# A fused encoder, router and expert network: the encoder's projection a step earlier, half of the shared expert's jobs behind the routed tiles, and the final sums taken as rows arrive

## The diff under test

In the encoder stage TensorE issues the output projection of group a+1 ahead of the turn (transpose) of group a, so ahead of its wait for the norm. VectorE samples the first norm's input of group a+1 right after the scales of step k, and takes the moments of step k+1 at the end of step k. ScalarE copies the router's logits of a group one step later. The first stage's `LATE` has two groups instead of one.

In both expert stages four shared jobs (`EARLY` = 4) stand ahead of the tiles and four behind them. The gates are computed in job 1. The rows of the second choice are loaded by the SyncE queue, alternating with those of the first, into two weight buffers that the tiles have left, after the last tile's second product. The loads wait for the tiles' stores alone, and the sum of a group waits for that group's two loads and its shared job. In the first expert stage the norms are taken for two groups at a time.

```diff
 TS = GRP
 NTILE = TOK * 2 // TS + NE - 1
 NJOB = NGRP + NTILE
+EARLY = NGRP // 2
 NSLOT = NTILE * TS
 ROW = D + 3
 NSRC = NE * TOK // TS
 NPICK = TOK
-LATE = ((NGRP - 1,), (NGRP - 2, NGRP - 1))
+LATE = ((NGRP - 2, NGRP - 1), (NGRP - 2, NGRP - 1))
...
                 if a < NGRP:
                     at_least(act, T2, a - 1)
                     lanes.apply(act, k, 0, y1[:, a % 2], blk[:, a % 2], blk_done)
+                if 0 <= r:
+                    front.keep_logits(act, r)
                 if 0 <= b < NGRP:
                     at_least(act, x1_done, b - 1)
                     lanes.apply(act, k, GT, psB[:, :].rearrange("q (t d) -> q t d", t=GT), enc[:, b % 2], enc_done)
@@ -1225,11 +1228,9 @@
                     act.copy(blkT[:, a % 2], psT[:, :]).then_inc(blkT_done, 1)
                 if 0 <= c < NGRP:
                     lanes.apply(act, k, 2 * GT, kept.x[:, c], kept.f[:, c, :, 0:D], front.f_done)
+                    front.keep_turned(act, c)
                 if a + 2 < NGRP:
                     turned(a + 2)
-                if 0 <= c < NGRP:
-                    front.keep_turned(act, c)
-                    front.keep_logits(act, c)
 
         @block.vector
         def _(dve):
...
             dve.tensor_copy(kept.f[:, :, :, D], tokens[:, :].rearrange("q (n t) -> q n t", t=GT)).then_inc(fixed_tags, 1)
             dve.memset(kept.f[:, :, :, D + 1], -float(NPICK)).then_inc(fixed_tags, 1)
             dve.wait_ge(fixed_tags, 2)
+            def first_sum(n):
+                dve.wait_ge(o_mm, n + 1)
+                dve.wait_ge(xn_in[n % 3], 16 * (n // 3 + 1))
+                at_least(dve, blk_done, n - 1)
+                dve.tensor_tensor(y1[:, n % 2], psO[:, :].rearrange("q (t d) -> q t d", t=GT), xn[:, n % 3],
+                                  ALU.add).then_inc(y1_done, 1)
+                dve.wait_ge(y1_done, n + 1)
+                lanes.sample(dve, n, 0, y1[:, n % 2])
+
+            def second_sum(n):
+                dve.wait_ge(f_mm, n + 1)
+                lanes.sample(dve, n + 1, GT, psB[:, :].rearrange("q (t d) -> q t d", t=GT))
+
+            def residual(n):
+                dve.wait_ge(enc_done, n + 1)
+                dve.wait_ge(x_in[n], 16)
+                dve.tensor_tensor(kept.x[:, n], enc[:, n % 2], kept.x[:, n], ALU.add).then_inc(x1_done, 1)
+                dve.wait_ge(x1_done, n + 1)
+                lanes.sample(dve, n + 2, 2 * GT, kept.x[:, n])
+
+            first_sum(0)
+            lanes.moments(dve, 0, *lanes_of(0))
             for k in range(NGRP + 3):
                 a, b, c, r = k, k - 1, k - 2, k - 3
                 lo, hi = lanes_of(k)
-                if 0 <= c < NGRP:
-                    dve.wait_ge(enc_done, c + 1)
-                    dve.wait_ge(x_in[c], 16)
-                    dve.tensor_tensor(kept.x[:, c], enc[:, c % 2], kept.x[:, c], ALU.add).then_inc(x1_done, 1)
-                    dve.wait_ge(x1_done, c + 1)
-                    lanes.sample(dve, k, 2 * GT, kept.x[:, c])
-                if a < NGRP:
-                    dve.wait_ge(o_mm, a + 1)
-                    dve.wait_ge(xn_in[a % 3], 16 * (a // 3 + 1))
-                    at_least(dve, blk_done, a - 1)
-                    dve.tensor_tensor(y1[:, a % 2], psO[:, :].rearrange("q (t d) -> q t d", t=GT), xn[:, a % 3],
-                                      ALU.add).then_inc(y1_done, 1)
-                    dve.wait_ge(y1_done, a + 1)
-                    lanes.sample(dve, k, 0, y1[:, a % 2])
-                if 0 <= b < NGRP:
-                    dve.wait_ge(f_mm, b + 1)
-                    lanes.sample(dve, k, GT, psB[:, :].rearrange("q (t d) -> q t d", t=GT))
                 if c < NGRP:
-                    lanes.moments(dve, k, lo, hi)
                     lanes.scales(dve, k, lo, hi, [(blk_done, a - 1), (enc_done, b - 1), (front.f_done, c - 1)])
+                if a + 1 < NGRP:
+                    first_sum(a + 1)
                 if 0 <= r:
                     front.choose(dve, r)
                 if a + 2 < NGRP:
                     divide(a + 2)
+                if 0 <= b < NGRP:
+                    residual(b)
+                if a < NGRP:
+                    second_sum(a)
+                if b < NGRP:
+                    lanes.moments(dve, k + 1, *lanes_of(k + 1))
                 if 0 <= r:
                     front.place(dve, r)
...
             pe.wait_ge(late_in, 80)
             for k in range(NGRP + 3):
                 a, c, r = k, k - 2, k - 3
+                if a + 1 < NGRP:
+                    project(a + 1)
                 if a < NGRP:
                     pe.wait_ge(blk_done, a + 1)
                     at_least(pe, blkT_done, a)
                     for t in range(GT):
                         last = pe.transpose(psT[:, ds(t, P)], blk[:, a % 2, t, :], kept.ident[:, :])
                     last.then_inc(T2, 1)
-                if 0 <= r:
-                    front.rank(pe, r)
-                if a < NGRP:
                     if a == 0:
                         pe.wait_ge(wm_done, 2)
                         pe.wait_ge(stack_in[1], 16 * NPART)
@@ -1350,8 +1362,8 @@
                     for t in range(GT):
                         last = pe.matmul(psB[:, ds(t, P)], blkT[:, a % 2, ds(t, P)], wm[:, :], start=False, stop=(t == GT - 1))
                     last.then_inc(f_mm, 1)
-                if a + 1 < NGRP:
-                    project(a + 1)
+                if 0 <= r:
+                    front.rank(pe, r)
                 if 0 <= c < NGRP:
                     front.turn_rows(pe, c)
                 if a + 2 < NGRP:
...
-        lanes = Lanes(sc, GT, kept.eps)
+        lanes = Lanes(sc, 2 * GT, kept.eps)
         block = ctx.enter_context(nc.Block())
...
+        def is_tile(j):
+            return EARLY <= j < EARLY + NTILE
+
+        def tile_of(j):
+            return j - EARLY
+
+        def group_of(j):
+            return j if j < EARLY else j - NTILE
+
...
+        def y1(n):
+            return wt[:, 0:2].rearrange("q w k c -> q (w k c)")[:, ds(n, GRP)].bitcast(F32)
 
...
                     load_tile(k + 1)
                 load_weights(k)
             all_stored(sp)
+            sp.wait_ge(pr_mm, HM * (EARLY + NTILE))
             for n in range(NGRP):
                 sp.dma_start(y0[:, n].rearrange("q (t d) -> q t d", t=GT), near_rows(s["ys"][0:TOK], n)).then_inc(y_in[n], 16)
+                sp.dma_start(y1(n).rearrange("q (t d) -> q t d", t=GT), near_rows(s["ys"][NPICK:NPICK + TOK], n)
+                             ).then_inc(y_in[n], 16)
...
             for k in range(NTILE):
                 pool.wait_ge(tag_steps, 2 * (k + 1))
-                pool.wait_ge(y_out, NGRP + k + 1)
+                pool.wait_ge(y_out, EARLY + k + 1)
...
 
+            act.wait_ge(gap_done, 1)
+            act.activation(lead[:, :], gap[:, :], ACT.Exp).then_inc(lead_done, 1)
+
...
                                    bias=bias[:, bias_slot(j), u:u + 1]).then_inc(h_done, 1)
                     if u == 0 and j > 1:
                         keep_y(j - 2)
-                    if u == 1 and NGRP <= j + 1 < NJOB:
-                        act.wait_ge(X_done, j + 2 - NGRP)
+                    if u == 1 and is_tile(j + 1):
+                        act.wait_ge(X_done, tile_of(j + 1) + 1)
                         act.copy(fh[:, (j + 1) % 2], psX[:, :]).then_inc(fh_done, 1)
-                    if u == 3 and j - 2 >= NGRP:
+                    if u == 3 and is_tile(j - 2):
                         tile_out(j - 2)
             for j in (NJOB - 2, NJOB - 1):
                 keep_y(j)
-                tile_out(j)
-            act.wait_ge(gap_done, 1)
-            act.activation(lead[:, :], gap[:, :], ACT.Exp).then_inc(lead_done, 1)
-            all_stored(act)
-            for n in range(NGRP):
-                act.dma_start(turned(n).rearrange("q (t d) -> q t d", t=GT), near_rows(s["ys"][NPICK:NPICK + TOK], n)
-                              ).then_inc(y_in[n], 16)
             if out is None:
-                for n in range(NGRP):
-                    lanes.deviation(act, n, [(0, GT, True)])
-                    lanes.apply(act, n, 0, kept.x[:, n], kept.f[:, n, :, 0:D], f_done)
-                    if n > 0:
-                        act.wait_ge(TF, n)
-                        act.copy(turned(n - 1), psX[:, :]).then_inc(fT_done, 1)
+                for b in range(BATCH):
+                    lanes.deviation(act, b, [(0, 2 * GT, True)])
+                    for c in range(2):
+                        n = 2 * b + c
+                        lanes.apply(act, b, c * GT, kept.x[:, n], kept.f[:, n, :, 0:D], f_done)
+                        if n > 0:
+                            act.wait_ge(TF, n)
+                            act.copy(turned(n - 1), psX[:, :]).then_inc(fT_done, 1)
...
                 dve.wait_ge(tag_steps, 2 * k + 1)
                 dve.tensor_tensor(slot_id[:, k % 8], slot_row[:, k % 4], fields[:, :, 0], ALU.add).then_inc(tag_steps, 1)
 
```

(88 more changed lines are left out.)

## The program it belongs to

```
x = x + encoder_block(layernorm(x))      # attention, output projection, norm, two-layer product, norm
x = x + experts(layernorm(x))            # first expert stage
x = x + wkv_mix(layernorm(x))            # recurrent mix
x = x + experts(layernorm(x))            # second expert stage

def encoder_block(x):                    # after attention
    att_block = layer_normalize(att_out @ Wo.T + bo + x)
    return layer_normalize((att_block @ W1.T + b1) @ W2.T + b2 + att_block)

def experts(x):                          # 4096 tokens of 128, 8 experts, hidden 512
    shared = gelu(x @ Wfc_s + bfc_s) @ Wproj_s + bproj_s
    probs = softmax(x @ Wr);  topk_p, topk_i = top_k(probs, 2);  topk_p /= sum(topk_p)
    for e in range(8):
        routed += (gelu(x @ Wfc[e] + bfc[e]) @ Wproj[e] + bproj[e]) * gate[:, e:e+1]
    return shared + routed
```

## Baseline

| what | before |
|---|---|
| time, median of 3 runs (lowest to highest) | 1790.97 us (1786.8 to 1795.32) |
| the profiled execution: its time, its span | 1792.5 us, 1790.8 us |
| TensorE, VectorE, ScalarE, GpSimd busy over the span | 78%, 74%, 57%, 39% |
| encoder stage, window 1000 to 1040 us: TensorE, VectorE, ScalarE, GpSimd busy; granted clock | 27.25, 24.49, 19.43, 23.95 us of 40; 0.71 |
| first expert stage, window 1160 to 1180 us: TensorE, VectorE busy; granted clock | 19.72, 15.79 us of 20; 1.00 |
| first expert stage, window 1280 to 1300 us: TensorE, VectorE, GpSimd busy | 7.44, 4.13, 14.81 us of 20 |
| end of the span, window 1760 to 1791 us: VectorE busy; DMA | 17.60 us of 31; 203 GB/s |
| first instruction of the first expert stage; its last matmuls before the sums | 1074.35 us; 1288.72 us |

### Its profile

One profiled execution on the slowest core, in us unless ns is written; L12 is line 12 of the kernel. 1 busy time (PEld: TensorE's weight loads), 2 busy tenths in 40 slices (PEclk: granted clock), 3 DMA queues, 4 the chain that ended last, 5 costly groups with the idle time before them and its releaser, 6 DMA issues. The chain is left out here.

```text
span 1790.8 us, 35905 instructions
## 1 busy us (share of the span) xinstructions
PE 1403.8 (78%) x9802; PEld 779.2 (44%) x9802; DVE 1333.2 (74%) x2924; ACT 1016.3 (57%) x1944; POOL 689.6 (39%) x1118
## 2 busy tenths in 40 slices
PE   6588799999999999999956739999715442699991
PEld 2288133333333333333335627777512332577771
DVE  6601799998999999999725548877576888697774
ACT  2300388888888888888824434566542332356661
POOL 2400444444444444444300561166600046505653
PEclk8689699999999999999967758999957665799996
DMA  6974254444444455444444213487320001327764
GB/s 124 185 182 111 73 123 119 117 118 114 117 117 119 120 122 120 116 118 116 104 124 113 75 46 108 118 234 226 104 94 6 1 24 33 117 55 220 232 184 150
DMA packets 338667, 210.34 MB, mean 117 GB/s; under 512 B 125119, under 2 KB 294724, under 8 KB 338532
## 3 DMA queue, kind: packets, MB, share of 16 engines
q1 hardware_dynamic: 289808, 170.49, 36.8%
q0 software_dynamic: 34560, 31.84, 6.6%
q10 hardware_dynamic: 14212, 7.01, 1.4%
HBM read 129.97 MB, written 82.39 MB: 119 GB/s over the span
## 5 line engine op out<-in xcount | busy, mean ns | idle before, releaser
L774 DVE TENSOR_REDUCE at_qmax<-at_ps_s 128x1 f32<-128x512 f32 x1024 | 631.8, 682 | 57.9 <-PE at_ps_s L806 55.9
L747 ACT ACTIVATE at_probs<-at_ps_st 128x512 f32<-128x512 f32 x1024 | 572.6, 602 | 114.2 <-PE at_ps_st L821 101.8
L806 PE MATMUL at_ps_s<-at_ka,at_qa 56*128 56x512 bf16 x1024 | 345.5, 394 | 20.1 <-DMA at_ka<-s_k 16.1
L821 PE MATMUL at_ps_st<-at_qa,at_ka 59*128 59x512 bf16 x1024 | 339.0, 386 | 20.0 <-DMA at_qa<-at_mT 10.2
L827 PE MATMUL at_ps_o<-at_probs,at_va 128*9 128x256 f32 x4096 | 318.2, 382 | 17.6 <-ACT at_oT L758 8.9
L1484 POOL DMA_INDIRECT s_ys<-f_yt,f_slot_id x184 | 188.4, 1024 | 230.7 <-ACT f_yt L1505 187.4
L1514 ACT ACTIVATE f_h<-f_psH,f_bias 128x512 f32<-128x512 f32 x248 | 170.9, 689 | 166.2 <-PE f_psH L1661 163.9
L1109 POOL DMA_INDIRECT s_xs<-kp_f,kp_pos x104 | 113.6, 1092 | 228.2 <-DVE kp_pos L1098 123.5
L1611 DVE TENSOR_TENSOR f_hl<-f_h,f_hh 128x512 fp32r<-128x512 f32 x248 | 174.1, 702 | 8.5
L821 PEld LDWEIGHTS at_ps_st<-at_qa,at_ka 59*128 59x128 bf16 x1024 | 78.7, 93 | 228.2 <-issue 123.4
L688 POOL DMA_DIRECT2D at_ka<-s_k x256 | 146.9, 575 | 49.8 <-PE at_ps_st L821 28.3
(11 more groups left out here) (290 smaller groups left out, 2225.2 us busy)
## 6 DMA issues: line engine op xcount, KB each, us to landing
f_wt<-s_wsp SPq DMA_DIRECT2D x92, 512.0 KB, 4.4
s_xs<-at_blank SPq DMA_DIRECT2D x130, 262.0 KB, 4.6
at_qa<-s_q SPq DMA_DIRECT2D x128, 96.0 KB
at_ka<-s_k POOLq DMA_DIRECT2D x256, 48.0 KB, 3.1
f_xt<-s_xs SPq DMA_DIRECT2D x46, 262.0 KB, 3.8
s_wsp<-at_wsplit SPq DMA_DIRECT2D x64, 144.0 KB, 2.3
rb_window<-s_table SPq DMA_DIRECT2D x16, 516.0 KB, 4.4
at_wraw<-in_Wraw SPq DMA_DIRECT2D x64, 72.0 KB, 2.1
```

The source lines that it names most:

```text
L747: act.activation(probs[:, j // 2, ds(j % 2, 512)], ps_st[:, slot(p, j), :], ACT.Exp).then_inc(exp_done, 1)
L774: dve.tensor_reduce(qmax[:, b % 2, u // 2, u % 2:u % 2 + 1], ps_s[:, slot(b, u), :], AX_X, ALU.max).then_inc(max_done, 1)
L806: pe.matmul(ps_s[:, slot(b, u), :], qa[rows, b, ds(u // 2, P)], ka[rows, b, ds(u % 2, 512)], start=True, stop=True).then_inc(s_done, 1)
L821: pe.matmul(ps_st[:, slot(b, j), :], ka[rows, b, ds(j // 2, P)], qa[rows, b, ds(j % 2, 512)], start=True, stop=True).then_inc(st_done, 1)
```

## A guess before measuring

The prediction saw no single engine bounding the encoder stage, and loads and output bounding the last stage's end. Savings of 28 + 19 + 19 - 10 = 56 us gave 1735 us, range 1716 to 1755.

## Measured

Faster: a run takes 3.2% less time than it did.

The changed kernel takes 1735.01 us (median of four runs, 1731.27 to 1740.21) against 1793.14 us for the kernel before in the same comparison; the ratio is 0.9683, 95% interval 0.9646 to 0.9721. The other 5.8 us that the medians show lie in which executions were profiled (this one was the slowest of its four).

A forecast was written before the change was run, and what follows sets the result against it.

The forecast's parts named there:

- The encoder's step: Encoder stage: projection ahead of VectorE's 2.5 us wait cuts a step from 13.84 to about 11.2 us, saving some 20 us.
- The encoder's end: End of the encoder stage, set by GpSimd's scatters after routing: two late groups save 8 us more.
- takes that tail away: Encoder's end: two late groups remove GpSimd's scatters after routing, from 1060.78 to the last scatter's start at 1068.49.
- The total, 28 us predicted: Encoder stage: some 20 us from eight shorter steps and 8 us from two late groups.
- The ends of the expert stages: Both expert stages' ends: stores and first loads fit under four shared jobs, saving about 19 us each.
- The first tile: Start of each expert stage: the first tile waits for sixteen late scatters, costing about 5 us a stage.

## Review

### Why the prediction was right

The prediction said 1735 us, and 1735.01 us was measured. The mechanisms were mostly right, but the tenth of a microsecond is luck: the four executions of the changed kernel spread over 9 us, and the two profiled ones differ by 52.3 us where the prediction's sum has 56. The errors in its terms stayed small or offset each other.

**The main cause.** The kernel became faster because work that needs nothing from a wait now runs beside it: half of the shared jobs beside the stores and loads at the end of both expert stages (33 us of the gain with that part alone), and the projection and VectorE's sums ahead of the encoder's waits. The 52.3 us between the traces are 26.3 us in the encoder stage and 42.1 us behind the last jobs of the two expert stages (22.4 and 19.7), less 16.4 us by which TensorE's part of these stages, its jobs, became longer (8.5 and 7.9). With the expert part alone the kernel took 1757.92 us against 1791.33 us, with the encoder's order alone 1776.87 us, with two late groups alone 1781.72 us: 33, 14 and 10 us. That these add to 57, where the whole change gives 58, is partly chance, since the parts do hinder each other: from the first expert stage's start to the mixing stage's first matmul it took 254.7 us with the expert part alone and 261.5 us in the changed kernel, where that stage has sixteen late scatters instead of eight.

**The encoder's step.** The prediction had a step fall from about 13.8 to 11.2 us because TensorE's projection is put ahead of its wait for the norm, and had VectorE's wait of 2.5 us for it as the thing that goes. The direction was right and the size too small: the step is 10.0 us (13.3 before, both over seven steps). The same encoder code took 9.6 us a step in three other kernels' traces, so some tenths of that are chance. The step of the argument that failed is that TensorE's order does it. With that order alone the step was 11.7 us: VectorE no longer waited for the projection, but 2.1 to 2.4 us for the ranks. With VectorE's sums put first, its placing put behind the moments and ScalarE's copy of the logits a step later, it fell to 10.0 us.

**The encoder's end.** The prediction gave 8 us to the second late group, by taking away what GpSimd does behind the routing. Alone it gave 10.9 us: the next stage's start followed GpSimd's last scatter by 4.2 us even where VectorE's routing ended 1.8 us after that scatter, so all eight scatters counted, 10.3 us, and not only what stood behind the routing. But "takes that tail away" was wrong in the changed kernel: routing's last instruction starts at 1036.04, and GpSimd works until 1043.4. With the new order and seven groups of scatters in the stage GpSimd worked until 1054.2, 18 us behind the routing, and the next stage started 112.2 us after the first copied block; with six groups 103.7 us. Faster steps move the bound to GpSimd, at 1.285 us a scatter. The total, 28 us predicted, was 26.3; with six shared jobs in front and the same encoder code it was 28.9 (130.1 to 101.2 us).

**The ends of the expert stages.** 19 us each were predicted, 22.4 and 19.7 measured. Stores and first loads now run under the shared jobs: in the first stage the first sum starts 5.1 us before TensorE's last turn ends, and it started 16.0 us after it before. With only two shared jobs behind the tiles instead of four, the tail of the last stage was 26.1 us instead of 16.8. In the last stage the size was right for a wrong reason: the prediction took 6.3 MB at 203 GB/s or somewhat over as the bound. The loads ran at 331 GB/s in the 12.9 us ahead of TensorE's end, and what bounds the tail is VectorE, six groups of 2.23 us behind the last shared result. The 203 GB/s was a mean over a window with 6 us of idle queues in it: in the 24.8 us from the first load to the end the kernel before moved 255 GB/s.

**The first tile.** 5 us of cost a stage were predicted, as a wait for sixteen scatters. The wait is 4.68 us, though both of its ends came 2 us later than thought: TensorE wanted the tile 24.0 us after the stage's start (22 predicted) and had it after 28.7 (about 26.6). But the job phase, from the stage's start to the end of TensorE's last turn, grew by 8.5 and 7.9 us. The term that the prediction left out of its sum is the clock: the 5.0 us of work after the wait ran at a granted clock of 0.51 and 0.50 in the two stages, which loses 2.5 us (an estimate, half of that time). At the first stage's end TensorE waits another 1.95 us for VectorE's shared sum and then starts seven of its last 12 products 0.43 us apart instead of 0.23, 1.4 us more. TensorE's busy time in that job phase rose from 206.6 to 210.3 us by this, and the rest are waits. With two more shared jobs in front the first wait was gone, the longest wait at the end was 1.14 us, the clock stayed up behind it, and the job phases took 215.5 and 215.1 us. With eight scatters fewer the wait was 0.48 us, at the price of 8.5 and 11.5 us in the two stages before.

Two readings of rows were starts taken for ends (VectorE's last unit at 1283.93 and routing at 1060.78); they are off by 0.7 and 0.2 us and change nothing.

**What stays open.** No run splits the 1.7 us of the step that need VectorE and ScalarE between the two engines' orders and TensorE's clock. The granted clock over the last four steps was 0.72 before, 0.64 with TensorE's order alone and 0.78 in the changed kernel. Nor was a kernel run without any shared job behind the tiles, so how much of the 19 to 22 us the earlier loads and gates and the norms in pairs would give alone isn't known; two more jobs behind the tiles, four instead of two, gave 9.3 us in the last stage.

### What to carry to other kernels

When a stage's engines all idle a little, look for a chain through the orders of several programs. Here moving one engine's instructions moved the wait to another place (13.3 to 11.7 us a step, with a new wait of over 2 us), and moving those of three engines gave the rest (10.0 us). Work that needs nothing from a scatter, a load or a store is worth most beside it, and it has two places, in front and behind. Count the jobs that each side must cover, because a job moved from one wait to the other can win nothing (four and four took 1735 us, six and two 1742 us). And ask what bounds the stage once it is faster: of the 18 us that the encoder's new order left between routing and GpSimd, 8.5 us came to hand when eight scatters left the stage.

### What the runs showed of the hardware

TensorE's wait for the first tile cost more than its length. Windows of the changed kernel around the wait of 4.68 us for the first tile of the first expert stage (start:end, length, then TensorE, its weight loads, VectorE, ScalarE, GpSimd; granted clock; DMA share; GB/s):

```profile
1071.60:1074.00 2.40, 0.03 (x1) 0.00 (x0) 2.33 (x6) 0.64 (x2) 0.00 (x0) 1.00 0.00 0
1074.00:1076.30 2.30, 0.00 (x0) 0.00 (x0) 0.68 (x1) 0.00 (x0) 0.00 (x0) 0.59 0.57 134
1076.30:1081.30 5.00, 4.99 (x14) 4.11 (x15) 1.12 (x2) 1.16 (x2) 0.00 (x0) 0.51 0.57 153
1081.30:1090.00 8.70, 8.65 (x44) 6.83 (x44) 6.96 (x15) 4.59 (x8) 0.00 (x0) 1.00 0.15 33
```

The clock is 1.00 (2.4 GHz) at the start of the wait and falls before its end. It is 0.51 (the 1.2 GHz level) in 5.0 us of work without a gap, and 1.00 after it. With eight scatters fewer the wait was 4.2 us shorter, and the way from the stage's start to its first sum 5.9 us. The Trainium skill, "TensorE: Matmul & The Clock Gate", in its section on HAM oscillation, says that a wait for data can drop the array to half rate, so that the work after it starts slow; by that rule a wait costs more than its length. The trace agrees.

A shorter wait was enough once. At the same stage's end TensorE had waited 1.95 us until 1264.78:

```profile
1264.80:1265.80 1.00, 1.00 (x6) 0.89 (x7) 0.35 (x1) 0.00 (x0) 0.00 (x0) 0.88 0.98 371
1265.80:1268.80 3.00, 3.00 (x8) 2.30 (x7) 2.93 (x12) 0.00 (x0) 0.00 (x0) 0.50 1.05 402
1268.80:1269.80 1.00, 0.95 (x4) 0.46 (x2) 1.00 (x6) 0.01 (x1) 0.00 (x0) 0.91 1.05 391
```

With six shared jobs in front the wait there was 1.14 us, and the clock stayed at 1.00 (1254 to 1259 us of its trace). These are single cases, and no run here looked for a limit between them.

Between the end of GpSimd's last scatter in the encoder and the next stage's first instruction lie 4.2 us in the three kernels with six groups of scatters in the stage and 4.9 us in the five with seven: 1043.39 to 1047.62 in the changed kernel, 1061.80 to 1066.03 with two late groups alone, 1054.21 to 1059.1 with the encoder's order alone. With two late groups alone VectorE worked until 1063.6, and the gap behind GpSimd was still 4.2 us. Why it is longer with seven groups stays open.
